# Decoder layer on one core: the second FFN product with both parts of w2 in one 512-column matmul

**Trace summary.** How to read it: one execution, slowest core, us unless ns; L and a number is a source line. 1 busy time by engine, 2 the same in 40 slices (tenths; PEclk the granted TensorE clock), 3 DMA queues, 4 the chain that set the end, 5 groups by cost and what they waited for, 6 DMA issues and landing times.

```text
span 997.4 us, 22252 instructions
## 1 busy us (share of the span) xinstructions
PE 950.3 (95%) x7840; PEld 934.4 (94%) x7840; DVE 874.8 (88%) x2388; ACT 404.3 (41%) x1102; POOL 520.3 (52%) x702
## 2 busy tenths in 40 slices
PE   5588999999999999999999999999999999999897
PEld 3577999999999999999999999999999999999886
DVE  2488899999999999999999999999999999999883
ACT  2434344334344443434444343444444344443231
POOL 4056555455456555545654554565455456545540
PEclk9899999999999999999999999999999999999999
DMA  6410100111110011111001111100111110000000
GB/s 157 150 54 27 28 13 26 38 38 38 37 36 10 26 36 36 36 36 36 12 24 36 36 36 36 36 15 22 36 36 36 36 36 18 19 11 11 11 23 22
DMA packets 42050, 35.24 MB, mean 35 GB/s; under 512 B 12936, under 2 KB 41760, under 8 KB 42016
## 3 DMA queue, kind: packets, MB, share of 16 engines
q1 hardware_dynamic: 42016, 34.79, 11.3%
HBM read 26.39 MB, written 8.39 MB: 35 GB/s over the span
## 4 chain that ended last, share of the span: by engine, by line
PE 87%; DVE 7%; SPq 2%; DMA 1%; issue 1%; POOL 1%; ACT 0%; POOLq 0%; DVEq 0%; ACTq 0%
PE pH L724 17%; PE pH L742 17%; PE pV L495 9%; PE pA L495 8%; PE pB L495 7%; PE pC L495 5%; PE pD L495 4%; PE pH L727 3%; PE pE L495 2%; PE pB L614 2%; PE pB L618 2%; PE pB L578 1%; PE pD L578 1%; PE pC L578 1%; PE pE L578 1%; SPq L292 1%
## 5 line engine op out<-in xcount | busy, mean ns | idle before, releaser
L424 POOL TENSOR_TENSOR ve<-mv,eps_xattn 128x2 f32<-128x2 f32 x96 | 19.2, 200 | 287.1 <-DVE mv L979 287.1
L426 POOL TENSOR_TENSOR rstd<-ve,half 128x2 f32<-128x2 f32 x192 | 144.7, 754 | 15.0
L975 DVE BATCH_NORM_STATS2 st<-work 128x6 f32<-128x256 f32 x384 | 144.6, 418 | 6.6
L724 PE MATMUL pH<-x2T_hi,w_hi 128*128 128x256 f32 x512 | 149.0, 291 | 0.9 <-DVE work L1155 0.9
L742 PE MATMUL pH<-w_hi,hid_hi 128*128 128x256 f32 x512 | 147.0, 287 | 0.0
L742 PE MATMUL pH<-w_lo,hid_hi 128*128 128x256 f32 x512 | 144.4, 282 | 0.0
L742 PE MATMUL pH<-w_hi,hid_lo 128*128 128x256 f32 x512 | 144.3, 282 | 0.0
L724 PE MATMUL pH<-x2T_lo,w_hi 128*128 128x256 f32 x512 | 143.1, 280 | 0.0
L724 PE MATMUL pH<-x2T_hi,w_lo 128*128 128x256 f32 x512 | 142.9, 279 | 0.0
L986 DVE TENSOR_SCALAR work<-work,mv,rstd 128x256 f32<-128x256 f32 x256 | 122.3, 519 | 3.3 <-POOL rstd L426 2.3
L897 ACT ACTIVATE hid_hi<-pH 128x512 fp32r<-128x512 f32 x128 | 76.3, 596 | 109.8 <-PE pH L727 109.8
(11 more groups left out here) (212 smaller groups left out, 2970.1 us busy)
## 6 DMA issues: line engine op xcount, KB each, us to landing
x_sb<-in_x SPq DMA_DIRECT2D x32, 256.0 KB, 2.7
xT_sb<-in_xT SPq DMA_DIRECT2D x32, 256.0 KB, 2.9
out<-work SPq DMA_DIRECT2D x32, 256.0 KB, 2.2
ctx_sb<-in_ctxT SPq DMA_DIRECT2D x32, 120.0 KB, 3.0
work<-in_w1T SPq DMA_DIRECT2D x1, 1024.0 KB, 11.9
work<-in_w2T SPq DMA_DIRECT2D x1, 1024.0 KB, 14.4
work<-in_basisT SPq DMA_DIRECT2D x1, 256.0 KB, 3.9
work<-in_WqT SPq DMA_DIRECT2D x1, 256.0 KB, 5.0
```

The source lines that it names most:

```text
L426: pool.tensor_tensor(rstd[k][:, :], ve[k][:, :], half[:, :], ALU.pow).then_inc(s_rstd[k], 1)
L724: pe.matmul(pH[f % 2][:, cols(n, S)], lhs, rhs, start=(m == 0), stop=False)
L975: t = dve.bn_stats(st[k][:, c, :], src[:, c, :])
```

**Timings so far.**

| what | value |
|---|---|
| time, median of 3 runs | 996.49 us (995.76 to 996.51) |
| profiled execution's own time / its span | 999.11 us / 997.4 us |
| PE busy | 950.3 us (95%), 7840 matmuls |
| DVE busy | 874.8 us (88%) |
| POOL busy | 520.3 us (52%) |
| ACT busy | 404.3 us (41%) |
| share of the chain that ended last | PE 87%, DVE 7% |
| L742 (the second FFN product) in that chain | 17% |
| granted TensorE clock, mean | 0.994 |

**Task.**

```python
h = jnp.einsum('nd,ibd->nib', xf, w1b) + b1b          # 16 blocks of 64 hidden features
h = jax.nn.relu(jnp.where(mask[:, :, None], h, 0))    # the top 4 blocks of each token
y = jnp.einsum('nib,dib->nd', h, w2b) + b2            # 1024 -> 256: the second FFN product
x = _layernorm(x + y)                                 # the sixth norm of the kernel
```

**Modification.** w2's two parts lie side by side in one tensor. For each of the 8 slices of the hidden features, the rounded activations are multiplied by both parts in one matmul of 512 columns, and the rest of the activations by w2_hi in one of 256 columns, added to the left half. Token half c has bank c for itself, so the result stands as left plus right half of each bank. ScalarE copies the right halves to SBUF (a new step y1, lag 5, early in its turn), VectorE adds x2b to the left halves, and GpSimd adds the two. VectorE takes the sixth norm's statistics in a step of its own (st6), after sc of the next turn. h0 waits for VectorE's read (y_left). To make room, z2 lies in asum's buffer, and the waits that this needs move from ln2 to pv.

```diff
@@ -34,18 +34,18 @@
         ("x1t", 0), ("y1", 4),
     ],
     "scalar": [
-        ("x1t", 1), ("ctx", 1), ("lg", 4), ("zt", 2), ("qkv", 0), ("mt", 4), ("g", 1), ("cs", 2),
+        ("x1t", 1), ("ctx", 1), ("lg", 4), ("y1", 5), ("zt", 2), ("qkv", 0), ("mt", 4), ("g", 1), ("cs", 2),
         ("cx", 0), ("cpt", 2), ("h0", 4), ("ret", 0), ("s", 1), ("v", 1), ("h1", 4), ("pt", 1),
         ("h2", 4), ("z3t", 2), ("x2t", 3), ("h3", 4),
     ],
     "vector": [
-        ("sc", 0), ("h0", 4), ("s", 1), ("cpv", 2), ("ret", 0), ("ln5", 3), ("v", 1), ("ln3", 2),
+        ("sc", 0), ("st6", 5), ("h0", 4), ("s", 1), ("cpv", 2), ("ret", 0), ("ln5", 3), ("v", 1), ("ln3", 2),
         ("pt", 1), ("h1", 4), ("out1", 0), ("h2", 4), ("z3t", 2), ("ln6", 5), ("pv", 1), ("h3", 4),
         ("x2t", 3), ("ln1", 0), ("w1", 2), ("x1t", 0), ("ln2", 1), ("lg", 3), ("ln4", 2), ("tk", 3),
         ("ctx", 0), ("y1", 4), ("cs", 1), ("g", 0), ("x2sum", 2), ("cpt", 1),
     ],
     "gpsimd": [
-        ("x2sum", 3), ("cpv", 2), ("cx", 0), ("ln3", 2), ("out1", 0), ("ln5", 3), ("pv", 1),
+        ("x2sum", 3), ("y6", 5), ("cpv", 2), ("cx", 0), ("ln3", 2), ("out1", 0), ("ln5", 3), ("pv", 1),
         ("w1", 2), ("ln4", 2), ("ln2", 1), ("y1", 4),
     ],
 }
@@ -82,7 +82,8 @@
 
 
         pA, pB, pV, pC, pD, pE = (bank(n) for n in ("pA", "pB", "pV", "pC", "pD", "pE"))
-        pH = [bank("pH0"), bank("pH1")]
+        pHH = ctx.enter_context(nc.psum_tensor("pHH", [P, 2, 512], F32))
+        pH = [pHH[:, n, :] for n in range(2)]
 
 
 
@@ -99,7 +100,8 @@
         Wcv_hi, Wcv_lo = sb("Wcv_hi", [P, KC, E], F32R), sb("Wcv_lo", [P, KC, E], F32R)
         W1_hi, W1_lo = sb("W1_hi", [P, KC, E], F32R), sb("W1_lo", [P, KC, E], F32R)
         w1_hi, w1_lo = sb("w1_hi", [P, KC, FF], F32R), sb("w1_lo", [P, KC, FF], F32R)
-        w2_hi, w2_lo = sb("w2_hi", [P, FC, E], F32R), sb("w2_lo", [P, FC, E], F32R)
+        w2_both = sb("w2_both", [P, FC, 2, E], F32R)
+        w2_hi, w2_lo = w2_both[:, :, 0, :], w2_both[:, :, 1, :]
         rw_sb = sb("rw_sb", [P, KC, NBLK])
         rb_row = sb("rb_row", [P, TC, NBLK])
         g_row, be_row = sb("g_row", [P, TC, E]), sb("be_row", [P, TC, E])
@@ -160,7 +162,7 @@
         prT_hi, prT_lo = sb("prT_hi", [P, 384], F32R), sb("prT_lo", [P, 384], F32R)
         nmax, ssum, rsum = sb("nmax", [P, TC]), sb("ssum", [P, TC]), sb("rsum", [P, TC])
         asum = shared(3)
-        z2 = shared(8)
+        z2 = asum
 
         hg = shared(4)
         h = [sb(f"h_{i}", [P, TC, E]) for i in range(2)]
@@ -199,6 +201,7 @@
         maskT = [sb(f"maskT{i}", [P, S], F32R) for i in range(2)]
         hid_hi, hid_lo = sb("hid_hi", [P, FC, S], F32R), sb("hid_lo", [P, FC, S], F32R)
         ysum = shared(2)
+        y_right = shared(8)
         o_sb = [shared(14 + i) for i in range(2)]
 
         LN = range(1, 7)
@@ -480,12 +483,16 @@
                 after(pool, s["ysum"], b - 1)
                 pool.tensor_tensor(x2b[par][:, :, :], x2[:, :, :], b2_row[:, :, :], ALU.add).then_inc(s["x2b"], 1)
 
-            def y(b, par):
+            def yadd(b, par):
+                after(pool, s["y_left"], b + 1)
+                pool.tensor_tensor(ysum[:, :, :], ysum[:, :, :], y_right[:, :, :], ALU.add).then_inc(s["ysum"], 1)
+
+            def y6(b, par):
                 norm_scale(6, b, eps_block)
 
             run(pool, TURN["gpsimd"], dict(
                 cx=cx, out1=out1, pv=pv, ln2=ln2, cpv=cpv, ln3=ln3, w1=w1, ln4=ln4, x2sum=x2sum, ln5=ln5,
-                y1=y))
+                y1=yadd, y6=y6))
 
         @block.tensor
         def _(pe):
@@ -709,7 +716,7 @@
                     after(pe, s["x2Tl"], b + 1)
 
                     if f == 0:
-                        after(pe, s["ysum"], b)
+                        after(pe, s["y_left"], b)
                     elif f == 1:
                         after(pe, s_hlo[3], b)
                     else:
@@ -733,13 +740,12 @@
                 def step(b, par):
                     ready(pe, b, ("rest", REST["w2_lo"]))
                     after(pe, s_hlo[2], b + 1)
-                    terms = []
                     for k in range(FC):
-                        terms += split(hid_hi[:, k, cols(c)], hid_lo[:, k, cols(c)], w2_hi[:, k, :], w2_lo[:, k, :])
-                    for n, (lhs, rhs) in enumerate(terms):
-                        if n == 18 and c == 0:
+                        if k == FC - 2 and c == 0:
                             after(pe, s_hlo[3], b + 1)
-                        mm = pe.matmul(pH[0][:, cols(c, E)], lhs, rhs, start=(n == 0), stop=(n == len(terms) - 1))
+                        pe.matmul(pH[c][:, :], hid_hi[:, k, cols(c)], w2_both[:, k, :, :], start=(k == 0), stop=False)
+                        mm = pe.matmul(pH[c][:, 0:E], hid_lo[:, k, cols(c)], w2_hi[:, k, :], start=False,
+                                       stop=(k == FC - 1))
                     if c == TC - 1:
                         mm.then_inc(s["y_mm"], 1)
                 return step
@@ -898,9 +904,14 @@
                                    ACT.Relu).then_inc(s_hhi[f], 1)
                 return step
 
+            def y(b, par):
+                after(act, s["ysum"], b)
+                after(act, s["y_mm"], b + 1)
+                act.activation(y_right[:, :, :], pHH[:, :, E:2 * E], ACT.Copy).then_inc(s["y_right"], 1)
+
             run(act, TURN["scalar"], dict(
                 cx=cx, qkv=qkv, ret=ret_, ctx=ctx_, x1t=x1t, g=g, v=v, s=s_, pt=pt, zt=zt, cs=cs, cpt=cpt,
-                z3t=z3t, x2t=x2t, lg=lg, mt=mt, h0=hidden(0), h1=hidden(1), h2=hidden(2), h3=hidden(3)))
+                z3t=z3t, x2t=x2t, lg=lg, mt=mt, h0=hidden(0), h1=hidden(1), h2=hidden(2), h3=hidden(3), y1=y))
 
         @block.vector
         def _(dve):
@@ -1056,8 +1069,6 @@
 
             def ln2(b, par):
 
-                after(dve, s["zt_mm"], b)
-                after(dve, s["h"], b)
                 normed(2, z2, asum, b)
                 if isinstance(b, int) and b == 0:
                     ffn_weights(w2_lo, raw_w2, w2_hi, "w2_hi")
@@ -1149,10 +1160,12 @@
                 return step
 
             def y(b, par):
-                after(dve, s["y_mm"], b + 1)
+                after(dve, s["y_right"], b + 1)
                 after(dve, s["x2b"], b + 1)
                 after(dve, s_ln[6], b)
-                dve.tensor_tensor(flat(ysum), pH[0][:, :], flat(x2b[par]), ALU.add).then_inc(s["ysum"], 1)
+                dve.tensor_tensor(ysum[:, :, :], pHH[:, :, 0:E], x2b[par][:, :, :], ALU.add).then_inc(s["y_left"], 1)
+
+            def st6(b, par):
                 stats(6, ysum, s["ysum"], b)
 
             def ln6(b, par):
@@ -1164,7 +1177,7 @@
             run(dve, TURN["vector"], dict(
                 ret=ret_, ctx=ctx_, g=g, v=v, pt=pt, cpt=cpt, sc=sc, out1=out1, ln1=ln1, x1t=x1t, s=s_, pv=pv,
                 ln2=ln2, cs=cs, cpv=cpv, ln3=ln3, z3t=z3t, w1=w1, ln4=ln4, x2sum=x2sum, ln5=ln5, x2t=x2t,
-                lg=lg, tk=tk, h0=hidden(0), h1=hidden(1), h2=hidden(2), h3=hidden(3), y1=y, ln6=ln6))
+                lg=lg, tk=tk, h0=hidden(0), h1=hidden(1), h2=hidden(2), h3=hidden(3), y1=y, st6=st6, ln6=ln6))
 
 
 def kernel(x, ctx_1024, L0_attn_basis, L0_attn_q_coeffs, L0_attn_k_coeffs, L0_attn_v_coeffs, L0_attn_o_coeffs,
```

More of the change, by code:

```diff
@@ L231, in decoder_kernel @@
             "cpt_mm prcT prcTl rsumc cpv_mm csum h2g h2 x1c z3t_mm z3h z3l w1_mm fpre fsum z4g z4b x2p x2b "
-            "x2t_mm x2Th x2Tl lg_mm logit lmax prob top8 top4 struck nmask mt_mm maskT y_mm ysum").split()
+            "x2t_mm x2Th x2Tl lg_mm logit lmax prob top8 top4 struck nmask mt_mm maskT y_mm y_right y_left ysum").split()
         s = {n: sem(f"s_{n}") for n in names}
@@ L787, in ffn_weights @@
                 act.wait_ge(loaded[group], 16)
-                act.activation(flat(rounded), flat(raw_w), ACT.Copy).then_inc(done, 1)
+                act.activation(rounded, raw_w, ACT.Copy).then_inc(done, 1)
             def copy(dst, src, after_sem, n, done_sem):
@@ L831, in g @@
                 if isinstance(b, int) and b == 0:
-                    ffn_weights(w1_hi, raw_w1, "w1")
+                    ffn_weights(flat(w1_hi), flat(raw_w1), "w1")
             def v(b, par):
@@ L962, in ffn_weights @@
                 dve.wait_ge(made["rounded"], ROUNDED[name])
-                dve.tensor_tensor(flat(lo), flat(raw_w), flat(hi).bitcast(F32), ALU.subtract)\
+                dve.tensor_tensor(lo, raw_w, hi.bitcast(F32), ALU.subtract)\
                     .then_inc(made["rest"], 1)
@@ L1043, in s_ @@
                 if isinstance(b, int) and b == 0:
-                    ffn_weights(w1_lo, raw_w1, w1_hi, "w1_hi")
+                    ffn_weights(flat(w1_lo), flat(raw_w1), flat(w1_hi), "w1_hi")
             def pv(b, par):
@@ L1050, in pv @@
                 after(dve, s["pv_mm"], b + 1)
+                after(dve, s["zt_mm"], b)
+                after(dve, s["hg"], b)
                 for c in range(TC):
```

**Predicted.** The prediction took TensorE, busy for all of a 29.06 us steady turn, to set the pace. About -10 us saved there plus 2.7 us of longer end was given as about -7.5 us: 989 us, range 983 to 995.

**After the run.** New time over old: 1.0042, so close to no change.

The changed kernel takes 1002.04 us (median of 5 runs, 1000.43 to 1002.14) against 996.51 us before (5 runs, 995.76 to 998.9): ratio 1.0042, 95% interval 1.0031 to 1.0053. It is slower: by 4.2 us going by the ratio, by 5.5 us between the two medians. The two profiled executions differ by less in span, 1000.4 against 997.4 us.

The account below looks back on a forecast made before the run.

Parts of the forecast that it names:

- VectorE, with 2 us to spare: Steady turn: VectorE, busy 27.07 us against TensorE's 29.06, keeps up, so a turn shortens by what TensorE saves.
- only moved later: Sixth norm's statistics on VectorE: the change adds no VectorE work and none of it should hold TensorE in a steady turn.
- The strongest way to a slower end: GpSimd's addition and moved statistics use up VectorE's 2 us; TensorE waits some 0.3 us a turn more; 1,009 us; slower 0.10.
- The saving on TensorE: Second FFN product: a slice falls from 360 ns to 333 to 346, saving 0.22 to 0.43 us a turn, 7 to 14 us.
- The longer end: Last turns: ScalarE's copy added twice, GpSimd's addition once, 0.6 + 0.6 + 1.3 = 2.5 us, with semaphores 2.7.
- copy and addition don't hold TensorE in a steady turn: Steady turn: ScalarE's copy (some 0.6 us) fits before VectorE's sum; GpSimd's addition (1.27 us) follows the write of h.

**Why the prediction was wrong.**

989 us was forecast, in a range of 983 to 995, and 1002.0 us was measured: slower by 0.42%, where faster had the chance 0.81.

**Main cause: the statistics of the sixth norm were moved into a stretch of VectorE that had too little time for them.** VectorE's turn has two parts. Up to prcT_lo, the result of the last step in its list, it waits for TensorE anyway. From prcT_lo to nmask, the mask of the top blocks, it works nearly without a break, and TensorE's step mt, which transposes nmask, can't start before it. The change takes 1.01 us of statistics out of the first part and puts them in the second, behind sc. With the wide product alone (its right halves computed but left out of the sum) the kernel took 995.24 us, a ratio of 0.9975 to the kernel before on the same chip, and every steady turn 28.96 us. With nothing but the move of the statistics added to that, it took 999.39 us, a ratio of 1.0020, and a loop turn 29.10 us, like the changed kernel's 29.11. And with the statistics put back before the maximum over cs in the complete kernel, all loop turns were 28.96 us again, though that kernel's last turns and end were longer and its time 1003.90 us, a ratio of 1.0060. The stretch itself shows it: from prcT_lo to nmask's end it is 24.25 us in every loop turn that takes 28.96 us, and by turns 24.85 and 24.67 us in the changed kernel's loop, while from mt to prcT_lo it is 4.24 and 4.28 to 4.30 us.

**"VectorE, with 2 us to spare" was the step that failed.** The 2 us were what its busy time left of a turn (27.07 of 29.06 us). Part of it is pauses between an operation and the next that needs its result (0.03 to 0.10 us each in the traces), and part lies where moved work can't use it. In the stretch that matters there was less: with the wide product alone nmask was done 0.48 us before mt started, of which 0.4 could be used (mt never starts sooner than 0.05 us behind it), and VectorE waited some 0.2 us at one operation (x1T_lo) and 0.13 or 0.26 us at another. By these figures I estimate the room at 0.7 to 0.9 us, against 1.01 us moved in. The sentence that the statistics were "only moved later" treated a place in the order as free. The strongest way to a slower end named two things together. One, moved statistics that use up VectorE's reserve, came true at a fifth of the size (0.06 us a turn more than before, not 0.3). The other, GpSimd's addition slowing VectorE, cost no turn. Slower had been given a chance of 0.10.

**The saving on TensorE was mis-sized, and that is the larger part of the 13 us between forecast and measurement:** some 10 us were counted and 2.4 to 2.5 came, where the moved statistics cost 4.1. The prediction took 13 ns of each 120 ns matmul as not streaming, from one column a cycle, and so 14 to 27 ns for each group of three (one slice of the hidden features) and 7 to 14 us in all. A slice takes 352 ns instead of 360, the wide matmul 234 and the narrow one 118, so the cost goes almost wholly with the columns, which the change doesn't reduce. A turn gains 0.09 us, and 28 turns 2.39 us, when nothing else is in the way. Even with everything right elsewhere, the sum would have been about -2.5 + 2.6, no change. (The forecast's own sum, -10 + 2.7, is -7.3 and not -7.5 us; both give 989.)

**The longer end was right.** 2.7 us were forecast; the copy and the addition in front of the last statistics cost 2.0 us, and the copy in front of the last h0 0.6. Set against the kernel that has the moved statistics but neither copy nor addition, the last turns and the end are 2.57 us longer (84.90 against 82.33), and the ratio goes from 1.0020 to 1.0042. With GpSimd's addition cut to one column the end was 1.1 us shorter (7.56 against 8.65 us) and the turn the same 29.11 us.

**That copy and addition don't hold TensorE in a steady turn was right too**: the complete kernel with the statistics put back before the maximum over cs has both, and loop turns of 28.96 us. Two other explanations fell: filling VectorE's new wait of 0.49 us before its maximum over cs left the turn at 29.11 us, since VectorE then waits 0.94 us at prcT_lo; and x2sum, VectorE's sum for the fifth norm, 1.03 us long instead of 0.68, is as long with GpSimd's addition cut to almost nothing (1.04), and with no addition and no copy in the kernel (1.03).

The sum by the trace: the start 1.0 us shorter, 28 turns +1.68 (-2.39 for the product, about +4.07 for the statistics), the last turns +0.3, the end +2.0; together 3.0 us of span. Without the start, whose first mt lies anywhere from 100.5 to 102.3 us in the eight profiled executions, it is 4.0 us, near the 4.2 us that the timed runs' ratio gives.

In the unrolled turns the moved statistics cost nothing, and the trace of the changed kernel shows why. There VectorE still waits 0.92 us at x1T_lo; in the loop that wait is gone, because the work in front of it is 1.3 to 1.5 us longer. 1.04 us of that is one operation of the sixth norm, which runs beside a GpSimd addition there, and some 0.35 us are longer pauses before the steps that aggregate statistics (0.10 instead of 0.03 us each):

```profile
203.33 0.73 DVE L997 TENSOR_SCALAR work<-work,mv,rstd 128x256 f32<-128x256 f32 x2
...
211.25 0.69 DVE L980 TENSOR_TENSOR x1T_lo<-pB,x1T_hi 128x512 fp32r<-128x512 f32 x1 [0.92 <-ACT x1T_hi L798]
...
465.91 1.76 DVE L997 TENSOR_SCALAR work<-work,mv,rstd 128x256 f32<-128x256 f32 x2
```

What stays open: why those pauses are longer in the loop, and why in every second turn two steps of that stretch come another 0.12 us later, which is where the alternation of 29.0 and 29.2 us lies. A handover without the longer end wasn't tried.

**What to carry to other kernels.**

Before moving a step in an engine's order, find the two waits between which it stood and the two between which it will stand: 1 us taken from a stretch that ends in a wait and put into one that ends in somebody else's wait cost 0.14 us a turn here, with the same work on every engine. Idle time summed over a turn doesn't say whether there is room; the distance from the result (nmask) to the step that needs it (mt), with the waits that stand in front of it in the same stretch, does. And before counting on fewer, wider matmuls, take the price per column from a stretch of the trace, and treat what one column a cycle would leave over as a bound and not as a saving.

**What the runs showed of the hardware.**

- An fp32r matmul of 512 columns takes 234 ns in a stream at a granted clock of 1.00, one of 256 columns 118: 1.10 and 1.11 cycles of 2.4 GHz a column, with next to nothing fixed, weight loads hidden.
- VectorE pauses longer in the loop than in the unrolled turns of the same program. From the start of the statistics to that of their aggregation it is 0.84 to 0.86 us in the loop (455.11 to 455.96 above; 0.98 for one pair in every second turn) and 0.77 to 0.79 unrolled, and there are six such pairs a turn. The kernel with the wide product alone shows the same pauses, 0.10 and 0.03 us, so they don't come from the moved statistics. A look at the first turns alone would have misled.
- In the changed kernel the sixth norm's pair of operations takes 1.76 us in the loop, beside GpSimd's x2b addition (466.24 to 467.52), and 0.73 in an unrolled turn, where the addition is the longer one, 1.46 against 1.28 us. With the wide product alone one operation of the pair takes 1.42 us in an unrolled turn too, so this goes with what runs beside it and not with the loop.
- A VectorE copy of 8 columns takes 1.09 us in the kernel after (the median of 32; the shortest takes 0.17). The one at 476.55 to 477.64 ends as GpSimd's multiplication beside it does (476.34 to 477.61). The Trainium skill (SBUF — State Buffer, SBUF: two separate sides) says that VectorE and GpSimd share one pair of ports as an exclusive lock, held for a whole instruction; by that rule, the trace agrees.
